# Pair loads gated on a slot's last readers and issued first, and contiguous rows of 1/std and shift in two buffers

### Which function is being tuned?

```python
h = jnp.maximum(_layernorm(x, axis=-1), 0.0)
x = x + _L0_gnn_ref(h, adj, ...)   # attention-weighted transition, three hops: relu(sum_k T^k h Wk + bk)
h = jnp.maximum(_layernorm(x, axis=-1), 0.0)
x = x + _L1_gnn_ref(h, adj, ...)   # two hypergraph convolutions, hidden width 512, layer norm between
h = jnp.maximum(_layernorm(x, axis=-1), 0.0)
x = x + _L2_gnn_ref(h, adj, ...)   # w = softmax(sum(q k^T * adj)); w * v
h = jnp.maximum(_layernorm(x, axis=-1), 0.0)
x = x + _L3_gnn_ref(h, adj, ...)   # relu(concat(x, adj x / degree) W^T)
return x
```

### Which lines change?

The load of a pair into a slot no longer waits for the previous pair's `x1`, but for the four operations that read the slot last, and it stands first in SyncE's step instead of fourth, one pair further ahead. The rows get two buffers, and each row lies contiguous in them; the columns are therefore written to DRAM transposed, in pieces of 4 bytes. `h0T_pre` is made in place of the transposed x, in the slot itself. The orders of the fill's and the drain's operations on TensorE, ScalarE, VectorE and GpSimd are changed as well; the order of a steady step is not, on any engine but SyncE.

```diff
-        norm0_rows = sb("norm0_rows", [N, N, 2, G])
+        norm0_rows = sb("norm0_rows", [N, 2, 2, G, N])
-        h0T_pre = sb("h0T_pre", [N, G, KD, N])
...
             def load_ahead(s, k):
                 if s.on(k - SLOTS) and s.past(k):
-                    sp.wait_ge(x1_done, s.n(k))
+                    sp.wait_ge(xb_done, s.n(k))
+                    sp.wait_ge(alpha_done, s.n(k))
+                    sp.wait_ge(edge_w_done, s.n(k))
+                    sp.wait_ge(h0T_raw_done, s.n(k))
                     load_pair(s.slot(k, SLOTS), s.i - k + SLOTS)
...
                     sp.wait_ge(shift_done[0], s.n(k))
-                    sp.dma_start(norm0_dram[s.i - k], norm0_cols[:]).then_inc(norm0_written, 16)
+                    sp.dma_start(norm0_dram[s.i - k].rearrange("a g n -> n a g"), norm0_cols[:],
+                                 allow_slow_non_contiguous=True).then_inc(norm0_written, 16)
                     sp.wait_ge(norm0_written, 16 * s.n(k))
-                    if s.past(k + 1):
-                        sp.wait_ge(h0T_raw_done, s.n(k + 1))
-                    sp.dma_start(norm0_rows[:], norm0_dram[s.i - k].partition_broadcast(N))\
+                    if s.past(k + 2):
+                        sp.wait_ge(h0T_raw_done, s.n(k + 2))
+                    sp.dma_start(norm0_rows[:, s.slot(k, 2)], norm0_dram[s.i - k].partition_broadcast(N))\
                       .then_inc(norm0_rows_loaded, 16)
...
             def step(s):
+                load_ahead(s, -1)
                 norm0_rows_by_dram(s, -3)
                 late_ahead(s, 0)
-                load_ahead(s, 0)
                 store(s, 3)
...
                     def row(n):
-                        return norm0_rows[:, :, n].rearrange("p n g -> p g n").unsqueeze(2).broadcast_to([N, G, KD, N])
+                        return norm0_rows[:, s.slot(k, 2), n].unsqueeze(2).broadcast_to([N, G, KD, N])
...
-                    pool.tensor_tensor(h0T_pre[:], xT_in[:, s.slot(k, SLOTS)], row(0), ALU.mult)\
+                    pool.tensor_tensor(xT_in[:, s.slot(k, SLOTS)], xT_in[:, s.slot(k, SLOTS)], row(0), ALU.mult)\
                         .then_inc(h0T_pre_done, 1)
...
-                    pool.tensor_tensor(h0T_raw[:], h0T_pre[:], row(1), ALU.add).then_inc(h0T_raw_done, 1)
+                    pool.tensor_tensor(h0T_raw[:], xT_in[:, s.slot(k, SLOTS)], row(1), ALU.add).then_inc(h0T_raw_done, 1)
...
-    norm0_dram = nc.dram_tensor("norm0_dram", (graphs // 2, n, 2, 2), F32).ap()
+    norm0_dram = nc.dram_tensor("norm0_dram", (graphs // 2, 2, 2, n), F32).ap()
```

More of the change, by code:

```diff
@@ L604, in fill @@
             def fill(s):
-                keep_busy(s, -1, 0, 8)
                 zb(s, 3, 0)
@@ L608, in fill @@
                 turn_h2(s, 2)
+                keep_busy(s, -1, 0, 8)
                 y0(s, 0, 0)
+                prepare_beta(s)
                 y0(s, 0, 1)
+                keep_busy(s, 0, 3, 6)
                 qkv(s, 2, 0)
                 qkv(s, 2, 1)
+                prepare_u(s)
                 output(s, 3, 0)
-                prepare_beta(s)
+                keep_busy(s, -3, 0, 18)
                 output(s, 3, 1)
@@ L620, in fill @@
                 weight_rows(s, 2)
+                score_rows(s, -1)
                 conv2(s, 1, 0)
-                score_rows(s, -1)
-                keep_busy(s, 0, 3, 6)
+                prepare_w2_mean(s)
+                gram(s, -1)
+                propagate(s, 0, 0)
+                propagate(s, 0, 1)
                 conv2(s, 1, 1)
[L625 to L630, removed]
                 conv1(s, 0, 0)
@@ L634, in fill @@
                 propagate2(s, 1, 1)
+                conv1(s, 0, 1)
                 keep_busy(s, -2, 0, 16)
-                conv1(s, 0, 1)
+                turn_h3(s, 2)
                 y1(s, -1, 0)
-                turn_h3(s, 2)
                 y1(s, -1, 1)
@@ L688, in drain @@
                 conv2(s, 1, 0)
+                conv2(s, 1, 1)
                 propagate(s, 0, 0)
+                keep_busy(s, PAIRS + 1, 6, 28)
                 propagate(s, 0, 1)
-                conv2(s, 1, 1)
-                conv1(s, 0, 0)
                 propagate2(s, 1, 0)
                 propagate2(s, 1, 1)
-                keep_busy(s, PAIRS + 1, 6, 28)
+                conv1(s, 0, 0)
                 conv1(s, 0, 1)
@@ L900, in fill @@
             def fill(s):
[L901 to L904, removed]
+                round_w3(s)
                 aT_part(s, 3)
                 norm3(s, 3)
-                round_u(s)
+                round_w1(s)
+                gm_part(s, 0)
+                tT_part(s, 0)
                 h3T_part(s, 3)
+                r_relu(s, 1, 0)
                 r_relu(s, 1, 1)
-                round_wqkv(s)
                 y1_part(s, 0)
@@ L913, in fill @@
                 rT_part(s, 1, 1)
-                round_w3(s)
-                round_w1(s)
+                round_hop2(s)
+                round_wqkv(s)
+                round_w2(s)
+                h2T_part(s, 2)
                 rT_part(s, 1, 0)
-                h2T_part(s, 2)
-                round_w2(s)
                 zb_part(s, 3)
@@ L921, in fill @@
                 qkv_part(s, 2)
+                out_relu(s, 3)
                 r_squares(s, 1)
-                out_relu(s, 3)
                 y2_part(s, -1)
@@ L927, in fill @@
                 leaky_scores(s, -1)
+                round_u(s)
                 score_exp(s, -1)
+                round_hops(s)
                 ph_part(s, 0)
-                round_hops(s)
             def step(s):
@@ L973, in drain @@
                 out_relu(s, 3)
+                weight_exp(s, 2)
                 norm1(s, 0)
-                weight_exp(s, 2)
                 ph_part(s, 0)
@@ L1321, in fill @@
                 rT_rest(s, 1, 1)
-                bias_rows(s)
                 edge_sizes(s, -1)
                 h2T_rest(s, 2)
+                wqkv_rest(s)
                 rT_rest(s, 1, 0)
@@ L1329, in fill @@
                 sum1(s, 0)
-                scale_w2(s)
-                copy_beta(s)
+                u_rest(s)
                 stats1(s, 0)
                 weights(s, 2)
+                scale_w2(s)
                 scores(s, -1)
+                copy_beta(s)
                 degrees(s, 2)
+                bias_rows(s)
                 weight_max(s, 2)
@@ L1339, in fill @@
                 softmax(s, 2)
+                sum3(s, 2)
+                hop2_rest(s)
+                w2_rest(s)
+                stats3(s, 2)
                 w3_rest(s)
[L1341 to L1345, removed]
                 alphas(s, -1)
                 ph_rest(s, 0)
+                hops_rest(s)
                 row_sums(s, -1)
@@ L1351, in fill @@
                 r_scaled(s, 0, 0)
+                sum2(s, 1)
                 centre_w2(s)
                 tT_rest(s, -1)
-                sum2(s, 1)
                 stats2(s, 1)
                 r_scaled(s, 0, 1)
-                hop2_rest(s)
+                copy_u(s)
+                h3T_rest(s, 2)
+                aT_rest(s, 2)
                 incidence(s, -2)
-                w2_rest(s)
-                h3T_rest(s, 2)
-                u_rest(s)
                 w1_rest(s)
                 y1_rest(s, -1)
-                aT_rest(s, 2)
             def step(s):
@@ L1408, in drain @@
                 weights(s, 2)
+                degrees(s, 2)
                 weight_max(s, 2)
@@ L1411, in drain @@
                 sum3(s, 2)
-                ph_rest(s, 0)
                 yp_whole(s, 1)
                 stats3(s, 2)
-                degrees(s, 2)
-                r_scaled(s, 0, 0)
+                ph_rest(s, 0)
                 sum2(s, 1)
                 stats2(s, 1)
+                r_scaled(s, 0, 0)
+                aT_rest(s, 2)
                 r_scaled(s, 0, 1)
                 h3T_rest(s, 2)
-                aT_rest(s, 2)
             steps(fill, step, drain)
@@ L1560, in fill @@
                 residual1(s, 0)
+                r_mean(s, 0, 1)
                 sum4(s, 3)
                 r_mean(s, 0, 0)
-                r_mean(s, 0, 1)
                 scaled_incidence(s, -2)
@@ L1584, in drain @@
             def drain(s):
+                r_inverse_std(s, 1)
+                residual1(s, 0)
                 sum4(s, 3)
-                r_inverse_std(s, 1)
                 inverse_std(s, 2, 3)
                 times_degree(s, 2)
+                inverse_std(s, 1, 2)
                 r_mean(s, 0, 0)
-                inverse_std(s, 1, 2)
-                residual1(s, 0)
                 r_mean(s, 0, 1)
```

### What did one profiled run look like?

The page is one execution under the profiler, slowest core; times in us unless marked ns, Lnnn a source line. Parts: engine busy times, 40 slices in busy tenths (PEclk is TensorE's granted clock), DMA queues, the critical chain, the costliest instruction groups (busy, mean ns, idle before and its releaser), DMA issues.

```text
span 1590.1 us, 33581 instructions
## 1 busy us (share of the span) xinstructions
PE 1484.3 (93%) x10932; PEld 1407.9 (89%) x10932; DVE 1287.1 (81%) x4243; ACT 1011.7 (64%) x2569; POOL 1041.5 (65%) x1868
## 2 busy tenths in 40 slices
PE   5799999999999999999999999999999999999986
PEld 5789989989999989989999998999899998999985
DVE  3788888878888888888888887888888888888862
ACT  2467667667666666666666765766666766766662
POOL 3557667667667667766766766766766766766741
PEclk8999999999999999999999999999999999999997
DMA  5122122112122112212212212212212212211100
GB/s 189 38 60 74 38 74 74 45 67 74 46 66 74 58 54 74 69 43 74 70 42 74 74 38 74 74 38 74 74 38 74 74 43 68 74 47 65 41 14 14
DMA packets 48237, 98.38 MB, mean 62 GB/s; under 512 B 13632, under 2 KB 22208, under 8 KB 48064
## 3 DMA queue, kind: packets, MB, share of 16 engines
q1 hardware_dynamic: 48064, 96.24, 19.3%
HBM read 79.31 MB, written 16.91 MB: 61 GB/s over the span
## 4 chain that ended last, share of the span: by engine, by line
PE 35%; DMA 22%; DVE 17%; POOL 14%; issue 8%; SPq 3%; ACT 1%; POOLq 0%; ACTq 0%
DMA pair_in<-in_pairs 21%; PE psum L383 8%; PE psum L385 7%; PE psum L384 7%; POOL h0T_raw L1490 6%; POOL h0T_pre L1485 6%; DVE stats L1076 4%; DVE r_pre L1223 4%; PE psum L506 3%; PE psum L541 3%; DVE x L1248 3%; DVE moments L1084 2%; PE psum L449 2%; PE psum L575 2%; SPq L319 2%
## 5 line engine op out<-in xcount | busy, mean ns | idle before, releaser
L383 PE MATMUL psum<-wk_hi,h0T_hi 128*128 128x256 f32 (+1 forms) x768 | 232.6, 303 | 16.0 <-DVE h0T_lo L1152 12.4
L1445 POOL TENSOR_TENSOR var_eps<-moments,eps_ln 128x2 f32<-128x2 f32 x256 | 71.0, 277 | 257.7 <-DVE moments L1084 257.7
L384 PE MATMUL psum<-wk_lo,h0T_hi 128*128 128x256 f32 (+1 forms) x768 | 216.9, 282 | 0.0
L385 PE MATMUL psum<-wk_hi,h0T_lo 128*128 128x256 f32 (+1 forms) x768 | 216.0, 281 | 0.0
L383 PEld LDWEIGHTS psum<-wk_hi,h0T_hi 128*128 128x128 f32 x768 | 145.5, 189 | 24.8 <-DVE h0T_lo L1152 13.2
L383 PE MATMUL psum<-w_hi,h3T_hi 128*128 128x256 f32 x512 | 152.7, 298 | 7.1 <-DVE zb_lo L989 4.2
L1519 POOL TENSOR_TENSOR trans<-alpha,row_inv 128x256 f32<-128x256 f32 x64 | 39.2, 613 | 181.8 <-DVE row_inv L1183 181.8
L708 ACT ACTIVATE gm<-psum 128x256 f32<-128x256 f32 x64 | 24.6, 384 | 207.1 <-DVE node_inv L1133 207.1
L383 PE MATMUL psum<-w_hi,rT_hi 128*128 128x256 f32 x512 | 155.3, 303 | 0.0
L845 ACT ACTIVATE r_dev<-r,r_nmean 128x512 f32<-128x512 f32 x128 | 91.5, 717 | 94.1 <-POOL r_nmean L1495 94.1
L385 PE MATMUL psum<-w_hi,h3T_lo 128*128 128x256 f32 x512 | 146.5, 286 | 0.0
(11 more groups left out here) (161 smaller groups left out, 5626.3 us busy)
## 6 DMA issues: line engine op xcount, KB each, us to landing
pair_in<-in_pairs SPq DMA_DIRECT2D x63, 768.0 KB, 6.0
norm_rows<-norm_dram SPq DMA_DIRECT2D x64, 256.0 KB, 4.2
out_x<-x SPq DMA_DIRECT2D x64, 256.0 KB, 6.1
aT_late<-in_pairs SPq DMA_DIRECT2D x64, 128.0 KB, 4.3
x<-in_w SPq DMA_DIRECT2D x2, 512.0 KB, 9.5
norm_dram<-norm_cols SPq DMA_DIRECT2D x64, 2.0 KB, 1.4
pair_in<-in_pairs SPq DMA_DIRECT2D x1, 512.0 KB, 4.9
wk_f<-in_wk SPq DMA_DIRECT2D x1, 512.0 KB, 5.5
```

The lines of the kernel that those rows point to most:

```text
L383: pe.matmul(dst, lh, rh, start=first, stop=False)
L384: pe.matmul(dst, lh, rl, start=False, stop=False)
L385: last = pe.matmul(dst, ll, rh, start=False, stop=n == len(terms) - 1)
L1445: pool.tensor_tensor(var_eps[layer][:], moments[layer][:, :, 1], eps_ln[:], ALU.add)\
```

### What were the times without the change?

| quantity | value |
|---|---|
| time, median of 3 runs | 1593.44 us (1587.44 to 1597.62) |
| profiled execution | 1592.0 us, span 1590.1 us |
| busy over the span | PE 1484.3 us (93%), DVE 1287.1 (81%), POOL 1041.5 (65%), ACT 1011.7 (64%) |
| PE busy from 0 to 50 us | 30.23 us, granted clock 0.90 |
| PE busy from 200 to 1400 us | 1147.15 of 1200.00 us, granted clock 1.00 |
| DVE, POOL, ACT busy from 200 to 1400 us | 1011.52, 826.66, 796.07 us |
| PE busy from 1540 to 1590 us | 33.97 us, granted clock 0.81 |
| transfer of a pair, issue to landing, median | 6.0 us |
| write of the columns; read of the rows, median | 1.4 us; 4.2 us |

### Faster or slower?

The edit cost 0.56% of the run time.

The changed kernel takes 1600.9 us in the median (1594.74 to 1606.99, 20 runs), the kernel before 1591.85 us in the same number of runs: the ratio is 1.0056, 95% interval 1.0042 to 1.0071. It is a little slower, where a gain of 52 us was forecast. Its profiled execution has a span of 1602.6 us.

A forecast was written before the change was run, and what follows sets the result against it. TensorE was taken to set the steady pace, with one wait of 1.04 us per step, 62 us at most over some 60 steps. Taking 85%, 1593.4 - 52 = 1541 us, range 1527 to 1560.

The forecast's parts named there:

- VectorE's wait should vanish: Steady steps: the early-fetched pair has over 20 us in hand for a transfer of about 6 us, removing 2.0 us per step.
- Even 15 us more would be hidden: SyncE's norm write in 512 pieces of 4 bytes: its rows are used only in the following step, so slowness stays hidden.
- The strongest way to the other side: Scattered write of about 25 us makes SyncE need some 26.5 us per step, not 23.5: about 1785 us; slower by over 1%: 0.04.
- I take 85% of it, 52 us: TensorE's steady steps: share taken of the 62 us saving at most, as some wait returns behind another VectorE operation.
- the 62 us that were given as the most: TensorE's wait before the transposes of L575: 1.04 us per step over some 60 steps, the most that could be saved.
- The reordered fill and drain I put at plus or minus 5 us: Changed operation orders in fill and drain: an effect of plus or minus 5 us, with no rows to size them.
- A shorter row read on GpSimd is off the path: GpSimd's reading of the rows: shortening it was taken to be off the path; no size given.

### Why was the prediction wrong?

The prediction said that the pair would no longer keep VectorE, that TensorE would so lose a wait of 1.04 us per step, and that the write in 4-byte pieces would be hidden even if it took 15 us longer, as its rows are needed a step later; it expected 1541 us.

**The main cause.** The write of the columns in 512 pieces of 4 bytes holds SyncE for 9.1 to 12.3 us in the steady steps (median 9.5), because SyncE waits for its landing before it issues the rows; with 16-byte pieces the same wait was 1.4 us in the median. Behind it in SyncE's order stands the store of the result. The store was late, GpSimd waited 155.3 us in 1200 us for it before it could overwrite the result's buffer, and TensorE waited 52.6 us at new places, as much as it had waited before (52.8 us). With the store alone moved ahead of the write, and the write still at 8.4 us in the median, the kernel took 1514.67 us, 0.9551 of the kernel before (0.9516 to 0.9585); with the write alone put back to 16-byte pieces it took 1516.33 us, 0.9563. The change as it was made is at 1.0056. The change without the late store, that is the early load with the two row buffers and the product in place, is thus worth some 70 us; what the early load alone is worth was not tried. The late store took all of it back, together with the fill.

**Step by step.**

- "VectorE's wait should vanish": right. The wait for the pair, 100.2 us in 1200 us before, is not in the list after.
- "Even 15 us more would be hidden": this is the step that failed. The slack was read for one user of the queue, the rows. In the steady steps the rows were indeed in time; what stood behind the write in the same engine's list, the store, was not looked at. The slow write was given a price only for the case that SyncE's whole step became too long, with a write of about 25 us; the waits for the store began far below that, as the store's deadline is the next sum on GpSimd, not the end of SyncE's step. The kernel before, whose store left 7.2 to 8.2 us after the write, already had GpSimd wait for it in 8 of 51 steps, 5.0 us in all; with the store at 9.9 us and later GpSimd waited in every step.
- "The strongest way to the other side", a scattered write so slow that SyncE's step outgrows TensorE's: the right operation, with the wrong mechanism and so a price of 1785 us that nothing came near.
- "I take 85% of it, 52 us": too small for what the change is worth without the late store. With that out of the way the gain was 69.4 us (1585.71 - 1516.33) and 71.0 us, above even the 62 us that were given as the most. TensorE's visible wait was no bound: 1.04 us per step, where a step became 1.2 us shorter with the 16-byte write ((1475.6 - 1401.6) / 63) and 1.4 us with the store first. With the 16-byte write TensorE shows 1199.87 us busy in 1200 us, and with the store first 1200.00, but 9128 matmuls instead of 9025: a full busy row still held time. One piece of it shows: in the kernel with 16-byte pieces, and so strided rows, the weight loads of the sums over the adjacency waited 9.7 us for `qk_sb`, and in the kernel with the store first, whose rows are contiguous, this wait is not in the list.
- "The reordered fill and drain I put at plus or minus 5 us": right for the orders, since with the 16-byte write the old and the new ones gave 0.9564 and 0.9563 of the kernel before. But the first output came 14.7 us later, in the main by the write: in the fill the writes are in a row with the work, since each pair's rows are needed at once. GpSimd waited 44.5 us for rows in four places of the changed kernel, against 19.7 us in one before. Of the 14.7 us the write explains 9 us (119.9 us to the first output with the slow write and the store first, 110.9 with the 16-byte write). The other 5 us stay open; in the changed kernel the first five writes took 4.4 us longer than the same five with the store first, for a reason that no run shows.
- "A shorter row read on GpSimd is off the path": not quite. Contiguous rows cut GpSimd's two operations with the rows from 1563 and 1631 ns to 1297 and 1384, and with the store first a step is about 0.2 us shorter than with strided rows: (1389.0 - 1401.6) us over 63 steps. That pays for the slow fill, and the two kernels end level. The two differ in the rows and in the place of the store, so that the 0.2 us are the rows' is not shown by itself.

How the late sum cost TensorE its time is read from the trace, not tried by itself. GpSimd's late operation is the sum that makes the result, `x4`. In 22 of 51 steps, those with the longest waits for the store among them, the work behind it was late: GpSimd's 1/std inside the second layer, VectorE's `yp`, which is scaled by it, and TensorE's second convolution. In 25 others GpSimd's sum fell onto VectorE: in 22 onto one `alpha` operation of the first layer's attention, which took 1.36 to 1.40 us instead of 0.28, and in 3 onto the two sums of `x3`, the third layer's output, which took up to 1.94 us instead of 0.88. Behind them VectorE's `ph_lo` was late for TensorE's first convolution of the second layer, by 0.76 us in one such step. In both kernels without the late store (the store first, or 16-byte pieces) the sums of `x3` have a mean of 483 ns each and `alpha` 288 and 290 ns, against 482 and 285 before the change. The Trainium skill, in "SBUF — State Buffer", section "Who interferes with whom", says that a VectorE instruction with two inputs in SBUF contends with a GpSimd instruction that reads SBUF, and calls the port pair that the two share an exclusive lock. By that, as an estimate, a VectorE operation that comes second would wait out what is left of GpSimd's sum, 1.27 to 1.56 us long; the trace agrees as to size, with 1.06 us lost by the sums of `x3` in one step, and 1.08 to 1.12 us by an `alpha` operation in 22.

The Trainium skill, in "DMA: Bandwidth & Descriptors", section "Rules for kernel authors", says that a last dimension that is not contiguous lowers to one descriptor per element. The trace agrees: 24576 more packets over 64 writes, 384 more in each.

### What carries over to other kernels?

A slower transfer is not hidden because its own reader has slack: go through everything that its issuing engine does after waiting for it, and check the deadline of each, above all of stores whose buffer is written again early in the next step. Before a transfer is made slower, look whether anything behind it already waits now and then: here GpSimd's 5.0 us for the store in the kernel before were the warning. Waits that stand in an engine's list should be sorted by the deadline of what comes behind them; moving one line, with the slow write untouched, turned a loss of 0.6% into a gain of 4.5%. And where the gain vanishes although the predicted wait is gone, look for the engine that has a new wait (here GpSimd, 155.3 us for a store) rather than for a floor.

### What did the hardware show that was not expected?

- The same 2 KB from SBUF to DRAM took 1.4 us (median) as 128 pieces of 16 bytes, and 8.1 to 12.3 us in the steady steps, from issue to the issue of the waiting rows, as 512 pieces of 4 bytes: four times the pieces, some six to nine times the time.
- The engine that is off the critical path can slow another by when it runs. GpSimd's `x4` takes 1.27 to 1.29 us in the kernel before; moved by some 3 us, it fell onto VectorE's `alpha` or sums of `x3` in 25 of 51 steps, one `alpha` operation rose from 285 to 521 ns in the mean, and `x4` itself took up to 1.56 us.
- In the changed kernel a longer stop of TensorE also cost clock. It stood for 2.11 us before L568 at 853.46; from 852 to 857 us the granted clock is 0.66 in the mean, between the two levels of 1.2 and 2.4 GHz, and the products that follow take 0.42 us each, against 0.28 us in the step at 804 us:

```profile
...
852.00:857.00 5.00, 3.54 (x17) 3.54 (x18) 0.61 (x6) 2.58 (x6) 1.63 (x2) 0.66 0.41 131
857.00:862.00 5.00, 5.00 (x43) 4.96 (x42) 4.09 (x15) 3.15 (x11) 2.35 (x4) 1.00 0.06 9
...
```

That stop came from ScalarE's `qk_sb`, 2.49 us late for a reason that the trace does not name. In three more steps the clock fell behind TensorE's wait for `yp`, of 2.33, 2.73 and 2.79 us, each after one of GpSimd's longest waits for the store (4.70, 5.04 and 5.25 us); the granted clock was then 0.64, 0.69 and 0.76 in 4 us of those steps. These four steps took 27.1 to 28.4 us, where the median is 23.2. Between 200 and 1400 us the two kernels without the late store show a granted clock of 1.00.
